# Loading the attention weights as two half-piece transfers, with one half under way at a time

## The edit

Each `wqkv` piece is loaded by two transfers of 1024 columns. The semaphore of a buffer therefore rises by 32 per piece. Up to the first filling of the ring the two halves are issued one behind the other. From then on GpSimd also waits until the piece before has landed entirely, issues the first half, waits for it to land, and issues the second half. The other weights are loaded as before.

```diff
     def wait_piece(e, P, n):
         if n < NA:
-            e.wait_ge(S[f"dA{n % P.nra}"], 16 * (n // P.nra + 1))
+            e.wait_ge(S[f"dA{n % P.nra}"], 32 * (n // P.nra + 1))
...
                 if n >= P.nra:
                     wait_piece_free(e, P, n - P.nra)
                 p = P.first[n] if n < 6 else n
-                e.dma_start(out=M.ringA[p % P.nra][:], in_=wqkv[p]).then_inc(S[f"dA{p % P.nra}"], 16)
+                b = p % P.nra
+                if n >= P.nra:
+                    wait_piece(e, P, n - 1)
+                e.dma_start(out=M.ringA[b][:, 0:1024], in_=wqkv[p][:, 0:1024]).then_inc(S[f"dA{b}"], 16)
+                if n >= P.nra:
+                    e.wait_ge(S[f"dA{b}"], 32 * (n // P.nra) + 16)
+                e.dma_start(out=M.ringA[b][:, 1024:2048], in_=wqkv[p][:, 1024:2048]).then_inc(S[f"dA{b}"], 16)
```

## The computation

```python
xn = layernorm(x)
q, k, v = split(xn @ w_atten.T)              # rope on q and k
s = softmax(causal(q k^T / sqrt(128))) v @ w_proj.T
h = silu(xn @ w_gate) * (xn @ w_up)
h = keep_2_of_4_largest_by_magnitude(h)
out = x + s * silu(h @ w_down)
```

## Where the time went without the edit

| | us |
|---|---|
| median of the runs | 2183.7 (2183.61 to 2193.91) |
| profiled execution, its own time | 2187.39 |
| its span on the slowest core, core 6 | 2185.7 |
| spans of the even cores 0, 2, 4, 6 | 2176.4, 2184.9, 2176.9, 2185.7 |
| spans of the odd cores 1, 3, 5, 7 | 2143.3, 2152.4, 2147.5, 2150.0 |
| TensorE busy with matmuls, core 6 | 2109.3 (97%) |
| TensorE busy in 110 to 240 us, in 240 to 370 us | 125.63, 119.95 of 130 |
| granted TensorE clock in the same two stretches | 1.00, 0.97 |
| `d_s` store of 192 KB, issue to landing (median) | 2.8 |
| `wqkv` piece of 512 KB, issue to landing (median) | 7.1 |

### Its profile

One profiled execution on the slowest core, in us unless ns is written; L12 is line 12 of the kernel. 1 busy time (PEld: TensorE's weight loads), 2 busy tenths in 40 slices (PEclk: granted clock), 3 DMA queues, 4 the chain that ended last, 5 costly groups with the idle time before them and its releaser, 6 DMA issues.

```text
span 2185.7 us, 39483 instructions; the slowest of 8 cores (2143.3 to 2185.7 us)
## 1 busy us (share of the span) xinstructions
PE 2109.3 (97%) x13880; PEld 1323.3 (61%) x13920; DVE 853.1 (39%) x1543; ACT 657.4 (30%) x1490; POOL 136.8 (6%) x260
## 2 busy tenths in 40 slices
PE   4999989999899999999999999999999999999998
PEld 3666666666566666666666666666665666666665
DVE  5677777777200443334444433344444110111011
ACT  5666656665331222222222222222221000000000
POOL 0000000000000000000000000000000000000000
PEclk9999999999999999999999999999999999999999
DMA  9665666646666333344343444454444966665561
GB/s 245 94 99 96 107 83 104 104 84 112 98 149 144 68 68 69 68 68 68 68 69 67 83 87 79 89 91 89 91 88 87 301 134 128 133 126 112 127 133 45
DMA packets 176602, 227.18 MB, mean 104 GB/s; under 512 B 104850, under 2 KB 141714, under 8 KB 174738
## 3 DMA queue, kind: packets, MB, share of 16 engines
q0 software_dynamic: 36864, 134.23, 37.1%
q1 hardware_dynamic: 139538, 90.34, 16.5%
HBM read 306.84 MB, written 28.31 MB: 153 GB/s over the span
## 4 chain that ended last, share of the span: by engine, by line
PE 87%; DVE 5%; DMA 5%; issue 3%; DVEq 0%; ACT 0%; SPq 0%; ACTq 0%
PE ps L670 44%; PE ps L688 23%; PE ps L537 6%; PE ps L639 6%; PE ps L525 5%; DMA arena<-arena 3%; DVE arena L928 2%; PE ps L597 1%; PE ps L568 1%; DMA arena<-xN 1%; PE ps L513 1%; DVE arena L868 1%; DVE arena L873 1%; DVE arena L897 0%; DVE arena L947 0%
## 5 line engine op out<-in xcount | busy, mean ns | idle before, releaser
L670 PE MATMUL ps<-arena 128*128 128x384 bf16 x5952 | 967.4, 326 | 0.0
L670 PEld LDWEIGHTS ps<-arena 128*128 128x128 bf16 x5952 | 582.4, 98 | 384.8
L688 PE MATMUL ps<-arena 128*128 128x384 bf16 x3072 | 499.4, 326 | 2.5 <-DVE arena L1008 2.5
L688 PEld LDWEIGHTS ps<-arena 128*128 128x128 bf16 x3072 | 300.5, 98 | 201.4 <-issue 2.9
L1008 DVE TENSOR_TENSOR arena<-arena,ps 128x384 f32<-128x384 f32 x186 | 102.9, 553 | 658.9 <-PE ps L670 632.3
L537 PE MATMUL ps<-arena 128*128 128x384 bf16 x1536 | 284.6, 331 | 4.3 <-ACT arena L720 4.1
L838 ACT ACTIVATE arena<-arena 128x384 f32<-128x384 f32 x192 | 100.5, 524 | 607.4 <-DVE arena L1008 607.4
L537 PEld LDWEIGHTS ps<-arena 128*128 128x128 bf16 x1536 | 144.5, 99 | 88.9 <-issue 11.7
L1015 DVE TENSOR_TENSOR arena<-arena 128x384 f32<-128x384 f32 x48 | 26.8, 559 | 424.2 <-ACT arena L853 414.9
L853 ACT ACTIVATE arena<-ps 128x384 f32<-128x384 f32 x48 | 23.6, 491 | 475.5 <-PE ps L688 469.8
L800 ACT ACTIVATE arena<-ps,arena 128x128 f32<-128x128 f32 (+2 forms) x144 | 114.5, 795 | 123.6 <-DVE arena L941 122.3
(11 more groups left out here) (50 smaller groups left out, 1102.3 us busy)
## 6 DMA issues: line engine op xcount, KB each, us to landing
arena<-wgu POOLq DMA_DIRECT2D x128, 512.0 KB, 6.1
arena<-wd POOLq DMA_DIRECT2D x64, 512.0 KB, 6.3
arena<-wqkv POOLq DMA_DIRECT2D x48, 512.0 KB, 7.1
arena<-xN SPq DMA_DIRECT2D x9, 1024.0 KB, 12.9
d_s<-arena SPq DMA_DIRECT2D x48, 192.0 KB, 2.8
d_hT<-arena SPq DMA_DIRECT2D x24, 384.0 KB, 5.7
arena<-d_hT SPq DMA_DIRECT2D x4, 2304.0 KB, 17.6
arena<-d_s SPq DMA_DIRECT2D x48, 192.0 KB, 5.8
```

The lines of the kernel that those rows point to most:

```text
L670: mm = e.matmul(ps[2 * b + up][:, 0:P.tw], w[:, f, :], M.xn_own[:, f, t * P.tw:(t + 1) * P.tw], start=(f == 0), stop=(f == NF - 1))
L688: mm = e.matmul(ps[P.nt * (fc % P.fcs) + t][:, 0:P.tw], w[:, j, :], M.hT[16 * q + j][:, t * P.tw:(t + 1) * P.tw], start=(q == 0 and j == 0 ...
```

## Measured

Run time stayed within half a per cent, down by 0.33%.

With the halves the kernel takes 0.9967 times the time before (95% interval 0.9953 to 0.9981): faster by a third of a per cent, some 7 us of 2183.7. The medians over all runs, 2181.64 us after and 2192.21 us before, hold on both sides some executions in which the cores of one half of the chip had a lower granted clock; the ratio leaves those out. The profiled execution took 2180.4 us, with spans of 2176.4, 2172.8, 2178.8 and 2177.6 us on the even cores.

A forecast was written before the change was run, and what follows sets the result against it. The even cores were taken to set the time, with TensorE busy for 97% on core 6. About 9 us of waits and 2 us of clock, 11 us off 2183.7, gave about 2173 us, between 2164 and 2188 us.

The forecast's parts named there:

- The loop's gain: In the loop over windows on core 6, L597's waits for DMA transposes, 13.0 us, would fall by about 9 us.
- a steadier clock: From 240 to 370 us, granted clock 0.97 against 1.00; fewer stops would return some 2 us.
- a quarter of the backlog: In the loop, with one half under way, a transpose meets a quarter of the bytes queued before; four windows' slack covers most delays.
- that the start hardly moves: At the start, 31.8 us of layernorm waits hardly move; first pieces get only an extra issue of 0.53 us each.
- The way to the slower side: In the loop, twelve halves need 66 us against 59.8; TensorE waits for weights, ending near 2210 us; slower by over 0.5%: 0.09.
- the estimate of 4 us a half: In the loop, a half lands in about 4 us, six pieces in some 54 us, close but enough against 59.8.

## Afterwards

### Why the prediction was right about the loop and wrong about the start

The outcome in one sentence: waiting for one load to land before the next is issued shortened the loop by some 10 us per even core, and cutting the first pieces by columns gave about 6.5 us of that back in the start, which leaves 0.33% (ratio 0.9967, 0.9953 to 0.9981) where 0.5% was forecast.

- **The loop's gain came as forecast, and on core 6 it was larger.** The forecast was that the waits of the product with v (L597) for its DMA transposes would fall by about 9 of 13.0 us on core 6, and that a steadier clock would return 2 us more, 11 us in all. Between 95 and 480 us they fell by 11.8 us on core 6, to 1.2, and on average over the four even cores from 12.9 to 1.1 us. The loop became 15.0 us shorter on core 6 (524.6 to 509.6 us) and 10.5 us on average (519.3 to 508.8). So 11 us fits the average and is too little for the core that it was worked out from; that is in part luck. The granted clock of core 6 from 240 to 370 us went from 0.97 to 1.00, but what that alone returned was not separated from the waits. A little was paid: on core 6 the scores' waits for the exponent on ScalarE rose from 1.0 to 4.0 us between 95 and 480 us. They rose too with the halves one at a time in the loop alone (2.6 to 4.3 us on the even cores), and not with halves and no wait between them (0 to 1.7); why was not tried.

- **The mechanism was the backlog, not the smaller transfer.** The forecast put both into one phrase (a quarter of the backlog, that is, of the bytes that lie ahead of a transpose). Apart from each other: whole pieces, each waiting for the one before to land, gave 0.9948 (0.9921 to 0.9975), with mean waits of 4.2 us. Halves without that wait left 14.4 us of waits on average and worst landings of a transpose of 10.2 to 12.8 us, as before (12.9 us of waits, 9.3 to 13.3 us). Halving on top of the wait took the waits from 4.2 to 2.0 us; whether that shows in the time is open, since the intervals overlap (0.9937, 0.9914 to 0.9961 with it).

- **The step that failed: that the start hardly moves.** The forecast gave the start no term. Its reason was that the waits for layernorm there stay, as the first pieces get no new wait, only one more issue of 0.53 us each on an idle engine. Those waits did stay (31.8 to 29.1 us on core 6), but a new one came. The reasoning counts GpSimd and not the DMA engines, which were full there: 1.00 to 1.03 of their time between 10 and 52 us in the profile before. A piece cut by columns has rows of half the length. Between 29 and 52 us the weights' queue moved 1.57 MB in 859 packets with the change, and 1.56 MB in 431 before. By its share of the 16 engines that is 0.224 us a packet in place of 0.354 (52.3% and 41.5% of 23 us, times 16, by packets): half the bytes, but 63% of the time. The first v piece landed at 52.3 us in place of 45.0, and TensorE stood 7.3 us for it on core 6 (6.4 to 7.3 us on the four even cores). The product that makes v from it then took 5.2 to 6.2 us on these cores in place of 3.66; on core 6 the granted clock, after these 7.3 us without work, was 0.69 in place of 1.00. The first scores came at 72.9 us on average in place of 66.3.

- **That this was the rows' length, and nothing else in the change, was shown by two runs.** With halves by columns in the start alone, and no wait of GpSimd, the piece was late as with the change (waits of 5.1 to 7.0 us). With halves by rows, as many transfers but rows of the old length, the wait was gone and the first scores came at 67.0 us. The Trainium skill, in "DMA: Bandwidth & Descriptors", section "Queues, rings and completion order", says that a DMA engine takes turns between its queues by packets. The trace agrees: between 24 and 31 us on core 6, with both queues at work, the weights' queue and the queue of x moved 158 and 161 packets before, 200 and 196 with the change. With smaller packets beside unchanged rows of x, that gave the weights 0.37 MB in place of 0.58, and x came earlier (a wait of 8.88 us for its tile, 11.43 before).

- **Without the start's loss the forecast would have been about met.** With whole pieces in the start and halves one at a time after it, the kernel took 0.9937 of the time before (0.9914 to 0.9961), some 14 us less where 11 were forecast, and its first scores came at 66.6 us. A late start is not made up later: with the halves by columns in the start alone the even cores took 4.8 us longer on average than before (2186.0 us, 7 executions, and 2181.1, 20 executions).

- **The way to the slower side did not come.** That way was that halves at 5.0 us each, and 0.53 us to issue, would starve TensorE, with 66 us for six pieces that have 59.8. A half landed in 4.2 us at the median between 95 and 480 us, GpSimd issued 78 halves in those 385 us, one every 4.9 us, and no wait for a weight piece appears in the loop. So the estimate of 4 us a half, close but enough, held.

- **Why 4 us per core made 7 us of time.** The metric takes the slowest core, and the waits for transposes differed by core (8.6 to 16.5 us before, 0.7 to 1.6 after). Over the executions that the ratios rest on, the spans of the even cores were 2181.1 us on average before (20 executions, taken beside the experiments) and 2176.9 with the change (15 executions), 4.2 less. Their standard deviation fell from 7.0 to 2.7 us, and so the slowest of the four fell by more, from 2188.4 to 2179.6 us on average. The two sets were not taken side by side. The forecast worked with one core and had no term for this.

### What to carry to other kernels

Where one queue carries large loads with slack and another small transfers that an engine waits for, let the large ones go one at a time: here the wait for the landing cost TensorE no wait for weights in the loop, and with whole pieces it took the worst landing of the small ones from 13.3 to 8.5 us on core 6 without changing any size. What it costs where the loads do not keep up with the buffers that come free, no run here shows. Before a load is cut, see whether its rows get shorter and whether the DMA engines are full at that place: in the start, rows of half the length made a piece 7 us late that a cut by partitions left on time. And price a change at each stage that it reaches, by the resource which is full there, not by the waits that it adds to the program.

### What was not expected of the hardware

Between 29 and 52 us, with the DMA engines full, halves by columns in the start alone took 7.1 us of all 16 engines per MB of the weights (52.3% of 23 us for 1.70 MB) and halves by rows 6.1 us (44.9%), as did whole pieces before (41.5% for 1.56 MB); with the change itself it was 7.7 us (52.3% for 1.57 MB). In the loop the shorter rows cost as well: 385 us held 19.40 MB of weights at 30.8% of the engines before, and 20.45 MB at 38.4% with the change, 6.1 and 7.2 us per MB. There no product waited for a weight piece; the median transpose landed in 3.9 us in place of 3.4.
